# Kernel tables made sooner, and the long transfers of x spread between the groups of Toeplitz tiles

**Profiler page.** How to read it: one execution, slowest core, us unless ns; L and a number is a source line. 1 busy time by engine, 2 the same in 40 slices (tenths; PEclk the granted TensorE clock), 3 DMA queues, 4 the chain that set the end, 5 groups by cost and what they waited for, 6 DMA issues and landing times.

```text
span 1688.4 us, 21980 instructions
## 1 busy us (share of the span) xinstructions
PE 1593.7 (94%) x8064; PEld 1358.5 (80%) x8064; DVE 1130.1 (67%) x1604; ACT 631.1 (37%) x828; POOL 245.5 (15%) x377
## 2 busy tenths in 40 slices
PE   2988999999999999899999999998999999899997
PEld 2988988788888888778888888886787888788886
DVE  6544597666677776887777777777575566666564
ACT  2211353333333333453333333335453344554341
POOL 5100022433542000000000000000112111212111
PEclk9999999999999999999999999999999999999999
DMA  8999657777777545545555555548687589687583
GB/s 307 357 333 327 241 153 228 233 216 213 196 200 209 155 151 182 179 125 175 175 175 174 175 175 175 162 125 315 201 283 254 163 273 331 218 291 262 179 273 117
DMA packets 206509, 366.23 MB, mean 217 GB/s; under 512 B 30435, under 2 KB 94755, under 8 KB 205859
## 3 DMA queue, kind: packets, MB, share of 16 engines
q1 hardware_dynamic: 174146, 296.60, 53.7%
q0 software_dynamic: 30080, 67.98, 13.5%
q10 hardware_dynamic: 2176, 0.26, 0.1%
HBM read 284.97 MB, written 113.54 MB: 236 GB/s over the span
## 4 chain that ended last, share of the span: by engine, by line
PE 68%; DMA 14%; DVE 10%; issue 3%; SPq 2%; ACT 1%; POOL 1%; DVEq 0%; ACTq 0%
PE ps L1039 61%; PE ps L1024 7%; DMA act_sums<-gq 3%; DMA tt<-k_pad 2%; DMA rraw<-wd_sums 1%; SPq L866 1%; DMA k_pad<-ksb 1%; DMA raw<-wgu 1%; DVE alo L1776 1%; DMA res<-y_first 1%; DMA wd_sums<-sw 1%; DVE res L1991 1%; DMA y_first<-res 1%; DVE wlo L1776 1%; DMA out<-res 1%
## 5 line engine op out<-in xcount | busy, mean ns | idle before, releaser
L1039 PE MATMUL ps<-xhi,whi 128*128 128x512 f32 (+1 forms) x1080 | 420.3, 389 | 20.8 <-DVE gq L1902 15.1
L1039 PE MATMUL ps<-xlo,whi 128*128 128x512 f32 (+1 forms) x1080 | 419.1, 388 | 0.0
L1039 PE MATMUL ps<-xhi,wlo 128*128 128x512 f32 (+1 forms) x1080 | 417.8, 387 | 0.0
L1039 PE MATMUL ps<-ahi,rhi 128*128 128x512 f32 (+1 forms) x760 | 270.6, 367 | 13.6 <-issue 5.5
L1039 PE MATMUL ps<-alo,rhi 128*128 128x512 f32 (+1 forms) x760 | 270.2, 366 | 0.0
L1039 PEld LDWEIGHTS ps<-xhi,whi 128*128 128x128 f32 x1080 | 205.0, 190 | 63.5 <-DVE gq L1902 17.7
L1039 PEld LDWEIGHTS ps<-xhi,wlo 128*128 128x128 f32 x1080 | 205.0, 190 | 41.6
L1039 PEld LDWEIGHTS ps<-xlo,whi 128*128 128x128 f32 x1080 | 205.0, 190 | 37.0
L1039 PE MATMUL ps<-ahi,rlo 128*128 128x512 f32 x560 | 220.7, 394 | 0.0
L1277 ACT ACTIVATE rhi<-rraw 128x640 fp32r<-128x640 f32 (+2 forms) x168 | 109.2, 663 | 187.9 <-DMA rraw<-wd_sums 90.6
L1039 PEld LDWEIGHTS ps<-ahi,rhi 128*128 128x128 f32 x760 | 145.2, 191 | 40.3 <-issue 17.7
(11 more groups left out here) (183 smaller groups left out, 2219.5 us busy)
## 6 DMA issues: line engine op xcount, KB each, us to landing
raw<-wgu SPq DMA_DIRECT2D x84, 512.0 KB, 5.3
tt<-k_pad SPq DMA_DIRECT2D x64, 512.0 KB, 7.7
araw<-act_sums SPq DMA_DIRECT2D x104, 256.0 KB, 6.7
loraw<-bgu_sel SPq DMA_DIRECT2D x84, 256.0 KB, 5.3
act_keep<-up SPq DMA_DIRECT2D x42, 512.0 KB, 3.9
araw<-act_keep SPq DMA_DIRECT2D x78, 256.0 KB, 4.8
res<-y_first POOLq DMA_DIRECT2D x64, 256.0 KB, 4.9
rraw<-wd_sums SPq DMA_DIRECT2D x48, 320.0 KB, 3.8
```

The lines of the kernel that those rows point to most:

```text
L1039: return nc.tensor.matmul(out, w, x, start=start, stop=stop, skip_group_check=True)
```

**Starting point.**

| what | value |
|---|---|
| measured time, median of 3 | 1690.5 us |
| the profiled execution's own time | 1690.04 us |
| its span | 1688.4 us |
| TensorE matmul busy | 1593.7 us (94%) |
| VectorE busy | 1130.1 us (67%) |
| `ps<-xr,tt` matmuls (convolutions), line 1024 | 154.6 us busy, 17.1 us idle before |
| mean granted TensorE clock | 0.986 |
| DMA over the span | mean 217 GB/s |
| DMA in 60 to 80, 80 to 100, 100 to 120, 120 to 140 us | 373, 387, 282, 359 GB/s |
| first convolution starts, last ends | 32.81 us, 201.44 us |
| median transfer of `par`, issued at 0.88 us | 2.4 us |

**Reference program.**

```python
def reference(x, length, lora_indices, ...):          # x: (32, 64, 1024)
    # 1: a long convolution along L for each of the H = 64 heads
    u = x * mask                                       # positions below length[b]
    K = 2 * einsum('hn,hnl->hl', Cs, exp(dtA * arange(L))).real   # (64, 1024)
    y = irfft(rfft(u, 2 * L) * rfft(K, 2 * L))[..., :L] + u * D
    x = x + y * mask
    # 2: a gated MLP with LoRA adapters chosen for each b; F = 2752, rank 16
    gate = x @ W_gate.T + 0.5 * lora(x, A_gate, B_gate)
    up = x @ W_up.T + 0.5 * lora(x, A_up, B_up)
    act = silu(gate) * up
    return x + act @ W_down.T + 0.5 * lora(act, A_down, B_down)
```

**Patch.** It makes the tables of groups 2 to 7 earlier: TensorE runs `k_group` for the group two ahead after head 5 of group 0 and after head 2 of every later group, instead of after the last head, and VectorE's steps move with it. The first exponential waits for `par` alone. On SyncE's queue one 2 MB transfer of x follows each group of tiles; the stores of x1 for quarters 1 to 3 stand behind all tiles.

```diff
--- before.py
+++ after.py
@@ -299,6 +299,9 @@
 def piece(n):
     return n if n < FT - 1 else n - 1
 
+
+
+READY = (5, 2, 2, 2, 2, 2, 2, 2)
 
 CAB, CPH, CPOS, CMASK, CAL, CBE, CNAL = 0, 64, 128, 136, 140, 141, 142
 NC_ = 143
@@ -444,6 +447,7 @@
         def sem(name):
             return ctx.enter_context(nc.semaphore(name))
 
+        s_par = sem("s_par")
         s_in = sem("s_in")
         s_idx = sem("s_idx")
         s_xq = [sem(f"s_xq{i}") for i in range(HQ)]
@@ -622,7 +626,7 @@
 
         @block.sync
         def _(sp):
-            sp.dma_start(par[:, :, :], par_d).then_inc(s_in, 16)
+            sp.dma_start(par[:, :, :], par_d).then_inc(s_par, 16)
             sp.dma_start(cst[:, :], cst_d).then_inc(s_in, 16)
             sp.dma_start(idx[0:1, 0:B], idx_d).then_inc(s_idx, 16)
             sp.dma_start(leni[:, :], bass.AP(tensor=len_d.tensor, offset=0, ap=[[0, P], [1, B]])).then_inc(s_in, 16)
@@ -725,22 +729,26 @@
 
             toeplitz_group(1)
             rows_in(1)
-            for q in range(1, HQ):
-                toeplitz_group(2 * q)
-                if q + 1 < HQ:
-                    reversed_in(q + 1)
-                    rows_in(q + 1)
-                x1_store(q - 1)
-                if q == HQ - 1:
-                    sp.wait_ge(s_gat, 2 * GU_SEL)
-                    load_ag(0, "A", 0)
-                    load_ag(0, "A", 1)
-                toeplitz_group(2 * q + 1)
+            toeplitz_group(2)
+            reversed_in(2)
+            toeplitz_group(3)
+            rows_in(2)
+            toeplitz_group(4)
+            reversed_in(3)
+            toeplitz_group(5)
+            rows_in(3)
+            toeplitz_group(6)
+            sp.wait_ge(s_gat, 2 * GU_SEL)
+            load_ag(0, "A", 0)
+            load_ag(0, "A", 1)
+            x1_store(0)
+            toeplitz_group(7)
             wait_lo("agA0", 0)
             load_raw(("wl", 0), wl_d)
             wait_lo("agA1", 0)
             load_ag(0, "B", 0)
-            x1_store(HQ - 1)
+            for q in range(1, HQ):
+                x1_store(q)
             wait_lo("wl", 0)
             load_ag(0, "B", 1)
             wait_lo("agB0", 0)
@@ -1030,9 +1038,9 @@
                 if h % HH == 0:
                     pe.wait_ge(s_xr[h // HH % 2], 16 * (h // HH // 2 + 1))
                 conv(h)
-                if h == 1:
+                if h == 0:
                     k_group(1)
-                if h % HG == HG - 1 and h // HG + 2 < NG:
+                if h % HG == READY[h // HG] and h // HG + 2 < NG:
                     k_group(h // HG + 2)
 
             def mm(out, w, x, start, stop):
@@ -1604,7 +1612,7 @@
                     yield step(V.scalar_tensor_tensor(p, p, 1.0 / f, r, ALU.add, ALU.mult))
                 yield step(V.scalar_tensor_tensor(dst, p, 1.0, bits.bitcast(F32), ALU.add, ALU.mult))
 
-            dve.wait_ge(s_in, 16 * 3)
+            dve.wait_ge(s_par, 16)
             s = {n: sm[n][:] for n in sm}
 
             dt, are, aim = s["z"][:, 0:H], s["z"][:, H:2 * H], par[:, 2, :]
@@ -1704,6 +1712,7 @@
 
 
             COEF = 13
+            dve.wait_ge(s_in, 16 * 2)
             first = Group(0, count[0])
             arguments(first)
             count[0] += first.n
@@ -1758,19 +1767,21 @@
                 V.copy_predicated(out, maskbits, ps[h % NCV][:, 0:C * B].rearrange("p (c g b) -> p c g b", c=C, g=G)
                                   ).then_inc(s_cev, 1)
 
-            for hq in range(HQ - 1):
-                for part in range(2):
-                    grp = group(2 * hq + part + 2)
-                    h0 = HH * hq + HG * part
-                    for h in range(h0, h0 + 4):
-                        evacuate(h)
+            grp = group(2)
+            arguments(grp)
+            for g in range(2, NG):
+                h0, at = HG * (g - 2), HG * (g - 2) + READY[g - 2]
+                for h in range(h0, at - 1):
+                    evacuate(h)
+                products(grp, True)
+                for h in range(at - 1, at + 1):
+                    evacuate(h)
+                k_out(grp, True)
+                if g + 1 < NG:
+                    grp = group(g + 1)
                     arguments(grp)
-                    for h in range(h0 + 4, h0 + 6):
-                        evacuate(h)
-                    products(grp, True)
-                    for h in range(h0 + 6, h0 + 8):
-                        evacuate(h)
-                    k_out(grp, True)
+                for h in range(at + 1, h0 + HG):
+                    evacuate(h)
 
             def sub(out, a, b):
                 return V.tensor_tensor(out, a, b, ALU.subtract)
```

**After the run.** New time over old: 0.991, so faster.

The kernel after the change takes 1672.85 us, median of four runs (1671.5 to 1678.41), against 1689.95 us (1688.38 to 1693.41) before on the same chip: a ratio of 0.991, 95% interval 0.9886 to 0.9934, or 17.1 us by the medians. The profiled execution took 1671.87 us, its span is 1670.2 us.

A forecast was written before the change was run, and what follows sets the result against it. Until 201 us TensorE's 64 Toeplitz convolutions were taken to bound the kernel. Waits of 10 to 12.8 us, 2 x 1.8 us and about 1 us made 14.5 to 17 us, taken as 15.5: 1675 us, range 1671 to 1682.

The forecast's parts named there:

- TensorE's waits for tiles: In the Toeplitz convolutions until 201 us: 17.0 us of waits in three pieces, two inner ones from one chain, all on the path.
- a group of tiles with one long transfer fits within 18.5 us of matmuls: Convolutions after the change: 4 MB of tiles and 2 MB of x per group take about 16 to 17 us.
- breaks this in both places: Chain behind the inner waits: tables about 12 us sooner from group 3 on, and one 2 MB transfer between two groups.
- the table's store needed 11.1 us: Small store to k_pad: takes 11.1 us because three 2 MB transfers stand ahead in the queues; only then tiles start.
- The waits, taken as up to 12.8 us: TensorE's waits for tiles: up to 12.8 us saved, 17.0 less 4.2 for the first tile's own transfer, which stays.
- the lower bound of 10 us: TensorE's waits for tiles: at least 10 us saved, by the chain's own gaps.
- 2 x 1.8 us: Convolution groups starting at 98.61 and 143.27 us: 1.8 us saved on each, at full rate once nothing stalls before them.
- 1 us at the start: Start of the kernel: about 1 us saved, as the first exponential no longer waits for the lengths, landing at 5.0 us.
- the moved stores cost little: End of convolutions: two stores go out during the last ones; the adapter tile behind is first used about 19 us after.
- the rival ending: Seam after convolutions: three stores delay last adapter and first weight tiles by over 15 us, about 1697 us; slower: chance 0.03.

**Why the prediction was right.**

The main cause is one place on SyncE's queue. At about 74 and 119 us the kernel before issued three 2 MB transfers of x in a row (reversed rows in, rows in, x1 out) ahead of the Toeplitz tiles of the next group. With the tables made early, so that nothing else held a tile back, the tile behind those 6 MB was issued at 77.6 us and landed 20.45 us later, at 98.05 us. In the kernel before itself, the first of the three was issued at 73.86 us and the first tile behind them landed at 98.57 us, 24.7 us later, while TensorE had work for 19.4 us (to 93.2 us): one group of convolutions, 18.5 us, and what lies around it. So TensorE stood still for 5.4 us there and 4.5 us at the second place, 9.9 us together, and ran at a lower clock behind both.

With only the stores of x1 taken out of those bursts, tables late as before, the tiles, issued at the same time, landed 8.5 us after their issue instead of 14.3 us (medians), both stalls were gone, and the kernel took 1673.22 us, no other than the whole change with 1672.85 us. With the loads spread as in the change, but the first three stores left among them, the stalls shrank to 2.8 us in three: 4 MB ahead of the tiles is about the limit here.

The Trainium skill, "DMA: Bandwidth & Descriptors", section "Queues, rings and completion order", says that each DMA engine goes round-robin between the queues that have work and takes the descriptors of one ring in order. The trace with the early tables alone agrees: with 6 MB in SyncE's queue the tile in that queue landed after all of them, at 98.05 us, while the 32 KB store issued on ScalarE's queue at 82.62 us landed after 6.2 us, ahead of two of the three 2 MB transfers and of the tile, all issued before it.

Point by point:

- That TensorE's waits for tiles are what the change removes, that they lie on the path, and that after it a group of tiles with one long transfer fits within 18.5 us of matmuls: right. The inner waits went from 9.9 us to none.
- That the change "breaks this in both places", by the earlier table as well as by fewer transfers: wrong in one half. With the early tables alone the kernel took 1693.12 us (ratio 1.0016, interval 0.9998 to 1.0035) and its MLP started 4.7 us later than before (208.64 against 203.99 us). With SyncE's order alone and late tables it took 1672.89 us. An earlier table lets the tile be issued 8.3 us sooner, behind the same bytes, and it lands at the same 98 us.
- That the table's store needed 11.1 us because three 2 MB transfers stood ahead: mostly wrong. Only two of them were issued ahead of the store, the third 0.04 us after it. With two the store took 10.5 us, and with a single 2 MB transfer (reversed rows in) ahead of it the tiles were still held until 9.9 us after its issue. The transfers delayed the tiles, which share their queue, and much less the store.
- The waits, taken as up to 12.8 us (17.0 less 4.2): mis-sized. The wait at the start is 7.1 us, since it begins before the first tile's own transfer of 4.2 us; 9.9 us were to be had, which the lower bound of 10 us had right and the upper bound did not.
- 2 x 1.8 us because the groups behind a stall would run at the full rate: right. In the kernel before they took 20.35 and 20.21 us with a granted clock of 0.90 and 0.91 (98 to 119 and 143 to 163 us), because it was 0.50, the 1.2 GHz level, in the first 1.7 to 2.4 us behind each stall. In the kernel after the same stretches are granted 1.00 and a group takes 18.52 us, together 3.5 us.
- 1 us at the start from the exponential's earlier wait: wrong, 0.1 us with that edit alone and 0.2 us in the kernel after. The first store left 1.7 us sooner and took 3.3 to 3.4 us instead of 1.7 us.
- That the moved stores cost little: right. The adapter tile behind them is asked for 1.3 us after the MLP's first matmul and lands 5.9 us later, before and after, and the rival ending (a pile-up there, 1697 us) did not come.

With these sizes the sum is 9.9 + 3.5 + 0.2 = 13.6 us, and the MLP does start 13.8 us sooner. The measured gain is 17.1 us by the medians, and 15.5 us had been forecast. That the forecast total is so close is in part luck: two terms were taken too large (up to 2.9 us of waits, 0.8 us at the start), and about 3 us came from elsewhere. The 13.8 us are explained; the 3 us beyond them are not. They may be scatter in part: the interval of the ratio is 11 to 19 us of gain and holds both numbers, but the two other kernels without a stall also gained more than 13.8 us (18.7 us with SyncE's order alone, 16.5 us with the stores alone moved). The traces don't tie the excess to the change: from the MLP's first matmul to the end of the span they took 1484.4 us before, 1480.0 us after, 1478.5 us with SyncE's order alone, but 1484.5 us with the stores of x1 alone moved, whose convolutions end just as early. The MLP is the same code in all of them, and how the difference arises stays open.

**What to carry to other kernels.**

Where one queue carries short transfers that feed the bottleneck engine and long ones that do not, count the bytes that stand ahead of the short ones at their worst moment, and compare the time they take with the work that the engine has in reserve: here 24.7 us from the first long transfer's issue to the tile's landing, against 19.4 us of work, and 23.9 us against the same at the second place, cost 13.4 us in all, a quarter of it by the lower clock behind the stalls. 4 MB of loads instead of 6 MB ahead cost nothing, 4 MB with a store among them 0.8 to 1.2 us each time. Take out of the burst what nobody waits for, stores first. Making a small product earlier helps only if the transfer that reads it does not queue behind the same bytes: look at when it lands, not at when it can be issued.

**What was not expected of the hardware.**

- The 32 KB store of a table into DRAM can stay open for microseconds while the DMA engines run nearly empty. With SyncE's order alone the store issued at 74.44 us held SyncE until 84.30 us (9.9 us), and from about 81.5 to 85 us the DMA engines moved only 127 down to 7 GB/s. Its time is not fixed: later stores in that trace took from 5.9 to 9.9 us, and the two that took 9.9 us were issued just behind a load of reversed rows, which itself landed only 0.9 us after the first of them. Why was not tried. DMA of that kernel from 74 to 99 us, in 40 slices of about 0.6 us: busy tenths, then GB/s:

```profile
DMA  9999999989983210008989998999999999999999
GB/s 393 406 393 393 465 439 428 424 371 482 423 373 127 83 54 28 26 7 242 288 170 295 229 236 282 393 420 419 420 419 426 413 426 419 433 387 337 382 390 409
```

- Issued 1.7 us earlier, the first of these stores did not let the tiles start much sooner: the first tile was issued at 28.47 us before and at 28.28 us after. In both traces the last of the first three 2 MB loads of x landed at 25.7 to 25.8 us, so the store that took 3.3 us at 24.9 us went out beside it and the one that took 1.7 us at 26.6 us did not. That this is the cause was not tried.
